# Low parts of the weights on GpSimd, a stacked half k tile, and a new order of the queues, in a state-space and FP4 feed-forward kernel

### What does this kernel compute?

```python
def reference(x, W_in, conv_w, conv_b, W_x, W_dt, b_dt, A_log, D, W_out, w_gate, w_up, w_down):
    x = x + attn(layernorm(x), ...)          # x is 4 x 1024 x 256, float32
    x = x + ffn(layernorm(x), ...)
    return x

def attn(x, ...):                            # 256 -> 2 * 512 -> 256
    xi, z = split(x @ W_in.T)
    u = silu(causal_conv4(xi) + conv_b)
    Bm, Cm = split(u @ W_x.T)
    delta = softplus(u @ W_dt.T + b_dt)
    dA, dB = exp(delta * A), delta * Bm      # 16 states
    # over the sequence: h = dA h + u dB;  y = h . C
    return ((y + u * D) * silu(z)) @ W_out.T

def fp4_quant_dequant(x):                    # blocks of 16
    scale = maximum(max(abs(xb)) / 6, 1e-12)
    xn = xb / scale
    return GRID[searchsorted(MID, abs(xn))] * sign(xn) * scale

def fp4_linear(x, w):
    return fp4_quant_dequant(x) @ fp4_quant_dequant(w).T

def ffn(x, ...):                             # 256 -> 704 -> 256
    return fp4_linear(silu(fp4_linear(x, w_gate)) * fp4_linear(x, w_up), w_down)
```

### What was edited?

- The low part of the input weights, of the 12 pieces of the gate and up weights and of the 2 pieces of the down weights is subtracted by GpSimd instead of VectorE. ScalarE makes a second, plain copy of each transposed piece in SBUF (`gu_raw`, `down_raw`), which GpSimd reads; the PSUM bank is free once both copies are made.
- In the down projection the half k tile (64 rows) is stacked: its upper 64 partitions hold the low part of the values, the weights are held twice, and one matmul does the high high and low high products. 17 matmuls a chunk instead of 18, one of them with 64 rows. Rescaling of the 704 columns takes two GpSimd instructions, and the low part two VectorE instructions.
- The second norm: `bn_stats` and `bn_aggr` on VectorE fall away. The residual's instruction also accumulates the row sum, ScalarE makes the negated mean and the sum of squares (two instructions a chunk), GpSimd makes the factor in three instructions instead of four; the factor lacks sqrt(256), which the scales of the quantised values take in.
- The loads: the identity is loaded first and alone; the rest of the constants comes after the input weights and the first pieces, and columns that are never read are not loaded. Loads of a piece, tile or chunk are put elsewhere in SyncE's list.
- The lists of all engines have a new order, with other lags; the pieces of the weights have their own slots. The old and new lists are cut here.

```diff
+        def scaled(q, n):
+
+            return NORM if q == "x" and n >= WX else 1.0
...
         def _(sp):
             sp.dma_start(prm[:], params).then_inc(params_in.sem, 16)
             sp.dma_start(xf[:], x_v[0]).then_inc(xf_in.sem, 16)
-            sp.dma_start(cst[:], consts).then_inc(consts_in.sem, 16)
+            sp.dma_start(ident, consts[:, 0:P]).then_inc(ident_in.sem, 16)
             sp.dma_start(win_raw, w_in_t).then_inc(win_in.sem, 16)
             sp.dma_start(qsrc["x"][:], w_gu_v[0]).then_inc(wx_in.sem, 16)
             sp.dma_start(qsrc["h"][:], w_down_v[0]).then_inc(wh_in.sem, 16)
+            sp.dma_start(cst[:, P:NLOAD], consts[:, P:NLOAD]).then_inc(consts_in.sem, 16)
             sp.dma_start(wbc_t[:], w_bc_t).then_inc(wproj_in.sem, 16)
             sp.dma_start(wout_t[:], w_out_t).then_inc(wproj_in.sem, 16)
...
                     pe.transpose(rest[:, i * P:(i + 1) * P], flat(qsum["h"][:])[:, i * P:(i + 1) * P], ident)
                 pe.transpose(last_but_one, flat(qsum["h"][:])[:, 4 * P:5 * P], ident)
-                pe.transpose(last, flat(qsum["h"][:])[:, 5 * P:FF], ident).then_inc(done.sem, 1)
+                pe.transpose(last, flat(qsum["h"][:])[:, 5 * P:], ident).then_inc(done.sem, 1)
 
             def chunk_hq(k):
                 pe.wait_ge(*q_done["h"].done(WH + k.n))
-                transpose_hq(tr_b[1], tr_b[0][:, 3 * P:4 * P], tr_b[0][0:FLAST, 2 * P:3 * P], hq_ps)
+                transpose_hq(tr_b[1], tr_b[0][:, 3 * P:4 * P], tr_b[0][:, 2 * P:3 * P], hq_ps)
 
             def down(k):
                 pe.wait_ge(*hq_set.done(k.n))
                 if k.n == 0:
                     pe.wait_ge(*wd_set.done(WH - 1))
-                passes = [(hq_hi, wd_hi), (hq_hi, wd_lo), (hq_lo, wd_hi)]
-                for n, (v, w) in enumerate(passes):
-                    for i in range(FK):
-                        last = pe.matmul(ffn_b[1][:, 0:DM], v[:, i, :], w[:, i, :], start=n == 0 and i == 0,
-                                         stop=n == len(passes) - 1 and i == FK - 1)
+                pe.matmul(ffn_b[1][:, 0:DM], hq_hi[0:FLAST, 0, :], wd_lo[0:FLAST, 0, :], start=True, stop=False)
+                for i in range(1, FK):
+                    pe.matmul(ffn_b[1][:, 0:DM], hq_hi[:, i, :], wd_hi[:, i, :], start=False, stop=False)
+                for i in range(1, FK):
+                    pe.matmul(ffn_b[1][:, 0:DM], hq_hi[:, i, :], wd_lo[:, i, :], start=False, stop=False)
+                pe.matmul(ffn_b[1][:, 0:DM], hq_hi[:, 0, :], wd_hi[:, 0, :], start=False, stop=False)
+                for i in range(1, FK):
+                    last = pe.matmul(ffn_b[1][:, 0:DM], hq_lo[:, i - 1, :], wd_hi[:, i, :], start=False, stop=i == FK - 1)
                 last.then_inc(down_ps.sem, 1)
 
             def transpose_gu(i, after_down):
 
                 pe.wait_ge(*q_done["x"].done(i.n))
                 if i.n >= 2:
-                    pe.wait_ge(*wx_set.done(i.n - 2))
+                    pe.wait_ge(*wx_copied.done(i.n - 2))
                 if after_down:
-                    pe.wait_ge(*wd_set.done(after_down - 1))
+                    pe.wait_ge(*wd_copied.done(after_down - 1))
                 for k in range(KD):
                     last = pe.transpose(ffn_b[i.n % 2][:, k * P:(k + 1) * P], flat(qsum["x"][:])[:, k * P:(k + 1) * P], ident)
                 last.then_inc(wx_ps.sem, 1)
...
+            def chunk_mean(k):
+                act.wait_ge(*x1_set.done(k.n))
+                act.activation(x1_mean[:, k.n:k.n + 1], x1_sum[:, k.n:k.n + 1], ACT.Copy, scale=-1.0 / DM).then_inc(mean_set.sem, 1)
+
+            def chunk_squares(k):
+
+                act.wait_ge(*mean_set.done(k.n))
+                if k.n:
+                    act.wait_ge(*stats[1].done(k.n - 1))
+                act.activation(squares[:], xr[k.j][:, k.c, :], ACT.Square, bias=x1_mean[:, k.n:k.n + 1],
+                               accum_out=x1_square[:, k.n:k.n + 1]).then_inc(stats[1].sem, 1)
+
...
-                               scale=-1.0 / TIE).then_inc(q_neg[q].sem, 1)
+                               scale=-scaled(q, n) / TIE).then_inc(q_neg[q].sem, 1)
...
-                act.activation(wgu_hi[:, :, g, o:o + w], src[:, :, 0:w], ACT.Copy).then_inc(wx_hi_set.sem, 1)
+                act.activation(wgu_hi[:, :, g, o:o + w], src[:, :, 0:w], ACT.Copy).then_inc(wx_copied.sem, 1)
+
+            def gu_raw(i):
+
+                g, o, w = gu_place(i.n)
+                src = ffn_b[i.n % 2][:, 0:KD * P].rearrange("p (k n) -> p k n", k=KD)
+                if i.n >= 2:
+                    act.wait_ge(*wx_set.done(i.n - 2))
+                act.activation(wx_raw[i.n % 2][:, :, 0:w], src[:, :, 0:w], ACT.Copy).then_inc(wx_copied.sem, 1)
 
             def copy_down(i):
                 act.wait_ge(*wd_ps.done(i.n))
                 cols = slice(i.n * P, (i.n + 1) * P)
                 act.activation(wd_hi[:, 2:, cols], by_k(ffn_b[1][:]), ACT.Copy)
                 act.activation(wd_hi[:, 1, cols], ffn_b[0][:, 0:P], ACT.Copy)
-                act.activation(wd_hi[0:FLAST, 0, cols], ffn_b[0][0:FLAST, P:2 * P], ACT.Copy).then_inc(wd_hi_set.sem, 1)
+                act.activation(wd_hi[:, 0, cols], ffn_b[0][:, P:2 * P], ACT.Copy).then_inc(wd_copied.sem, 1)
+
+            def down_raw(i):
+
+                if i.n:
+                    act.wait_ge(*wd_set.done(i.n - 1))
+                act.activation(wd_raw[:, 2:, :], by_k(ffn_b[1][:]), ACT.Copy)
+                act.activation(wd_raw[:, 0:2, :], by_k(ffn_b[0][:, 0:2 * P])[:, ::-1, :], ACT.Copy).then_inc(wd_copied.sem, 1)
...
-            def split_win():
-                dve.wait_ge(*win_split.done(0, 1))
-                dve.tensor_tensor(win_lo[:], win_raw, win_hi[:], ALU.subtract).then_inc(win_split.sem, 1)
...
             def residual(k):
                 dve.wait_ge(*o_ps.done(k.n))
                 dve.wait_ge(*xr_in[k.j][k.c].done(k.t // 2))
-                dve.tensor_tensor(xr[k.j][:, k.c, :], xr[k.j][:, k.c, :], tr_b[1][:, 0:DM], ALU.add).then_inc(x1_set.sem, 1)
-
-            def chunk_stats(k):
-                dve.wait_ge(*x1_set.done(k.n))
-                ln_stats(1, k.n, xr[k.j][:, k.c:k.c + 1, :])
+                dve.scalar_tensor_tensor(xr[k.j][:, k.c, :], tr_b[1][:, 0:DM], 1.0, xr[k.j][:, k.c, :], ALU.mult, ALU.add,
+                                         accum_out=x1_sum[:, k.n:k.n + 1]).then_inc(x1_set.sem, 1)
...
             def hq_low(k):
                 dve.wait_ge(*hq_hi_set.done(k.n))
-                dve.tensor_tensor(hq_lo[:], by_k(tr[:, HQ_AT:]), hq_hi[:], ALU.subtract).then_inc(hq_set.sem, 1)
-
-            def wd_low(i):
-                dve.wait_ge(*wd_hi_set.done(i.n))
-                cols = slice(i.n * P, (i.n + 1) * P)
-                dve.tensor_tensor(wd_lo[:, 2:, cols], by_k(ffn_b[1][:]), wd_hi[:, 2:, cols], ALU.subtract)
-                dve.tensor_tensor(wd_lo[:, 1, cols], ffn_b[0][:, 0:P], wd_hi[:, 1, cols], ALU.subtract)
-                dve.tensor_tensor(wd_lo[0:FLAST, 0, cols], ffn_b[0][0:FLAST, P:2 * P], wd_hi[0:FLAST, 0, cols],
-                                  ALU.subtract).then_inc(wd_set.sem, 1)
+                dve.tensor_tensor(hq_lo[:], by_k(tr[:, HQ_AT + P:]), hq_hi[:, 1:, :], ALU.subtract)
+                dve.tensor_tensor(hq_hi[FLAST:, 0, :], tr[FLAST:, HQ_AT:HQ_AT + P], hq_hi[FLAST:, 0, :], ALU.subtract).then_inc(hq_set.sem, 1)
...
-            def gu_low(i):
-                dve.wait_ge(*wx_hi_set.done(i.n))
-                g, o, w = gu_place(i.n)
-                src = ffn_b[i.n % 2][:, 0:KD * P].rearrange("p (k n) -> p k n", k=KD)
-                dve.tensor_tensor(wgu_lo[:, :, g, o:o + w], src[:, :, 0:w], wgu_hi[:, :, g, o:o + w],
-                                  ALU.subtract).then_inc(wx_set.sem, 1)
...
-                dve.memset(q0[j][:].bitcast(F32), 0.0)
-            dve.memset(wd_hi[:, 0, :].bitcast(F32), 0.0)
-            dve.memset(wd_lo[:, 0, :].bitcast(F32), 0.0).then_inc(cleared.sem, 1)
+                last = dve.memset(q0[j][:].bitcast(F32), 0.0)
+            last.then_inc(cleared.sem, 1)
...
+            def chunk_scale(k):
+
+                pool.wait_ge(*stats[1].done(k.n))
+                if k.n:
+                    pool.wait_ge(*normed[1].done(k.n - 1))
+                pool.tensor_tensor(lnt[1][:, 0, :], x1_square[:, k.n:k.n + 1], ln_c[:, 3, 0:1], ALU.add).then_inc(lnfac[1].sem, 1)
+                pool.wait_ge(*lnfac[1].done(k.n, 1))
+                pool.tensor_tensor(lnt[1][:, 1, :], lnt[1][:, 0, :], ln_c[:, 1, 0:1], ALU.pow).then_inc(lnfac[1].sem, 1)
+                pool.wait_ge(*lnfac[1].done(k.n, 2))
+                pool.tensor_tensor(lnt[1][:, 3, :], x1_mean[:, k.n:k.n + 1], lnt[1][:, 1, :], ALU.mult).then_inc(lnfac[1].sem, 1)
...
+            def split_win():
+
+                pool.wait_ge(*win_split.done(0, 1))
+                pool.tensor_tensor(win_lo[:], win_raw, win_hi[:], ALU.subtract).then_inc(win_split.sem, 1)
+
+            def gu_low(i):
+
```

(163 more changed lines are left out.)

971 lines of the change are left out of this document (542 added, 429 removed).

### What does the profiler show before the change?

How to read it: one execution, slowest core, us unless ns; L and a number is a source line. 1 busy time by engine, 2 the same in 40 slices (tenths; PEclk the granted TensorE clock), 3 DMA queues, 4 the chain that set the end, 5 groups by cost and what they waited for, 6 DMA issues and landing times.

```text
span 577.5 us, 10630 instructions
## 1 busy us (share of the span) xinstructions
PE 526.7 (91%) x3318; PEld 468.2 (81%) x3318; DVE 504.7 (87%) x1185; ACT 349.6 (61%) x788; POOL 275.1 (48%) x373
## 2 busy tenths in 40 slices
PE   1667778999999999999999999999999999999885
PEld 1455568879988898989988898889888998899774
DVE  5889897999799988998799979999899879888873
ACT  4367657755696448755785558745865577345331
POOL 1255535634465346634564345633763426644641
PEclk9976999999999999999999999999999999999997
DMA  7120210100000100010000100010000000000000
GB/s 277 54 80 20 73 38 1 46 2 8 12 20 19 56 19 19 19 54 13 20 10 19 56 20 19 19 56 20 19 10 18 21 10 20 20 27 11 20 11 27
DMA packets 16232, 18.55 MB, mean 32 GB/s; under 512 B 1584, under 2 KB 15536, under 8 KB 15920
## 3 DMA queue, kind: packets, MB, share of 16 engines
q1 hardware_dynamic: 16176, 17.87, 9.6%
HBM read 13.67 MB, written 4.19 MB: 31 GB/s over the span
## 4 chain that ended last, share of the span: by engine, by line
PE 75%; DVE 11%; issue 7%; ACT 6%; POOL 1%; ACTq 0%; DVEq 0%; POOLq 0%
PE ffn L481 18%; PE proj L392 13%; PE ffn L503 12%; PE tr L464 8%; PE proj L406 5%; PE y L448 4%; PE tr L456 2%; PE tr L488 2%; PE tr L423 2%; DVE u L1004 2%; PE tr L432 1%; PE tr L434 1%; PE tr L470 1%; ACT hq_hi L818 1%; PE y L450 1%
## 5 line engine op out<-in xcount | busy, mean ns | idle before, releaser
L1437 POOL TENSOR_TENSOR xq_sum<-xq_sum,xq_neg 128x256 f32<-128x256 f32 x44 | 36.6, 831 | 149.4 <-DVE xq_sum L1162 84.8
L812 ACT ACTIVATE sg<-ffn 128x256 f32<-128x256 f32 (+1 forms) x96 | 34.4, 359 | 89.4 <-PE ffn L481 89.2
L1431 POOL TENSOR_TENSOR hq_nrm<-hq_src,hq_inv 128x704 f32<-128x704 f32 x34 | 50.4, 1483 | 48.2 <-DVE hq_inv L1140 48.2
L1004 DVE SCALAR_TENSOR_TENSOR u<-proj,prm,u 128x511 f32<-128x511 f32 (+2 forms) x96 | 70.5, 734 | 2.1 <-ACT u L670 1.6
L1437 POOL TENSOR_TENSOR hq_sum<-hq_sum,hq_neg 128x704 f32<-128x704 f32 x34 | 48.0, 1411 | 35.6 <-DVE hq_sum L1162 35.6
L481 PE MATMUL ffn<-wgu_hi,xq_hi 128*128 128x512 f32 (+1 forms) x192 | 62.0, 404 | 0.8 <-DVE wd_lo L1190 0.8
L464 PE MATMUL tr<-wout_t,yg 128*128 128x256 f32 x256 | 61.0, 381 | 0.0
L392 PE MATMUL proj<-xn_hi,win_hi 128*128 128x512 f32 x128 | 45.4, 437 | 13.9 <-DVE u L1004 4.9
L481 PE MATMUL ffn<-wgu_hi,xq_lo 128*128 128x512 f32 (+1 forms) x192 | 56.5, 375 | 0.0
L481 PE MATMUL ffn<-wgu_lo,xq_hi 128*128 128x512 f32 (+1 forms) x192 | 56.4, 375 | 0.0
L464 PEld LDWEIGHTS tr<-wout_t,yg 128*128 128x128 f32 x256 | 46.2, 190 | 5.0
(11 more groups left out here) (167 smaller groups left out, 1540.8 us busy)
## 6 DMA issues: line engine op xcount, KB each, us to landing
xf<-in_x SPq DMA_DIRECT2D x8, 512.0 KB, 3.7
xr<-in_x SPq DMA_DIRECT2D x32, 128.0 KB, 2.1
out<-xr SPq DMA_DIRECT2D x32, 128.0 KB, 1.7
xq_src<-in_w_gu SPq DMA_DIRECT2D x12, 128.0 KB, 2.0
cst<-in_consts SPq DMA_DIRECT2D x1, 1176.0 KB, 6.4
u<-in_w_in_t SPq DMA_DIRECT2D x1, 1024.0 KB, 8.4
hq_src<-in_w_down SPq DMA_DIRECT2D x2, 352.0 KB, 5.8
wout_t<-in_w_out_t SPq DMA_DIRECT2D x1, 512.0 KB, 9.4
```

The source lines that it names most:

```text
L812: act.activation(sg[:, 256 * g:256 * g + GW[g]], ffn_b[g % 2][:, 0:GW[g]], ACT.Silu).then_inc(sg_set[g].sem, 1)
L1004: dve.scalar_tensor_tensor(dst, proj_b[b][:, 0:TILE - i], param("conv_w")[:, k:k + 1], dst, ALU.mult, ALU.add).then_inc(conv[m].sem, 1)
L1431: pool.tensor_tensor(qnrm[q][:], qsrc[q][:], qinv[q][:].unsqueeze(2).broadcast_to([P, QSH[q], BLK]), ALU.mult).then_inc(q_norm[q].sem, 1)
L1437: pool.tensor_tensor(qsum[q][:], qsum[q][:], qneg[q][:].unsqueeze(2).broadcast_to([P, QSH[q], BLK]), ALU.mult).then_inc(q_done[q].sem, 1)
```

### How fast was the old version?

| | before |
|---|---|
| median of 3 runs | 581.49 us (579.51 to 583.28) |
| the profiled execution's own time | 579.32 us |
| its span in the profile | 577.5 us |
| TensorE matmul busy | 526.7 us, 91% |
| VectorE busy | 504.7 us, 87% |
| ScalarE busy | 349.6 us, 61% |
| GpSimd busy | 275.1 us, 48% |
| chain that ended last, by engine | PE 75%, DVE 11%, issue 7%, ACT 6%, POOL 1% |

### What did the forecast say?

The prediction took TensorE to bound the middle and VectorE to pace the start; 3.8 us from the saved matmuls plus 7 us from the start made 10.8 us, so 570.5 us, range 561 to 581.

### Did it help?

Change in run time: +5.3%.

The changed kernel takes 611.62 us (median of 4 runs, 610.16 to 616.76) against 581.55 us, a ratio of 1.053 (95% interval 1.046 to 1.061): 5.3% slower. Its profiled execution has a span of 609.1 us.

The account below looks back on a forecast made before the run.

Parts of the forecast that it names:

- the new order of the lists: All queues: named as a risk; if TensorE waits 0.5 us in each of 32 chunks, 16 us more, about 587 us.
- work taken from VectorE gives nothing in the middle: Middle of the kernel: TensorE, busy 99.03 of 100 us, is the bound, so relieving VectorE there gains nothing.
- The matmul saved: Down projection: one matmul of 18 fewer, 0.12 us each, gives 3.8 us over 32 chunks.
- The start: First 120 us: VectorE paces TensorE; relieving it by near 11 us gains 7 us for the whole start.
- The first projection: Start: comes about 2 us earlier because the input weights' load now precedes most constants.
- GpSimd's low part: Start: the input weights' low part takes some 5 us on GpSimd instead of 2.3.
- The second norm on ScalarE: Each chunk: the norm passes through ScalarE three times, a risk of leaving TensorE waiting.

### Why was the prediction wrong?

The forecast was 570.5 us, 10.8 us faster: 3.8 us from one matmul less in each down group and 7 us from relieving VectorE in the start. The kernel became 30 us slower (611.6 us). The main cause is the new place of two small instructions on VectorE's list, worth 12 to 20 us, with a matmul on 64 partitions second, worth 6 to 14 us; each is worth more once the other is mended.

**The place of q0f (the main cause).** The forecast named the new order of the lists as a risk, priced at 0.5 us a chunk, said of no stage what would run beside it, and put it at nothing in the sum. This is the step that failed. q0f are two small products of VectorE in each tile (16x512 and 16x64, in `start_factors`). The new list moved them from ahead of the two scans that fill z_hi and z_lo to behind them, where GpSimd multiplies z_hi and z_lo. There each waits until GpSimd's instruction has ended: 1.42 us instead of 0.67, and 1.30 instead of 0.21. Moved back alone in the changed kernel they gave 12.7 us (611.6 to 598.9), and 20.2 us (605.6 to 585.4) where the 64-partition matmul had been mended too; the late place put into the kernel before cost 16 us (580.8 to 596.6). The 20.2 us compare two groups of runs; against each group's kernel before they are 18.

The forecast also said that work taken from VectorE gives nothing in the middle, since TensorE is busy for 99 of 100 us. That average says nothing of time added at one place. In the kernel before the chain of waits runs through TensorE there nearly all the way; with the 1.84 us of waiting (2.72 instead of 0.88 us) it goes through VectorE for 22 to 25 us of each tile of 65 (from 238 to 260 us, for one), q0f among them; and with q0f ahead of the scans and the 64 rows mended it has long stretches of TensorE alone again (226 to 285 us). Not all time on VectorE counts so: the sums of the second norm put back on it changed nothing (605.6 to 607.2 us). ScalarE waits for the late q0f as well (3.9 us over 6 tiles); it is not on the chain there, but no run tried the late place without GpSimd beside it.

The start is shorter by 5 to 7 us with q0f moved back. How much of that is the waiting is open. In the changed kernel the granted clock was 0.83 from 120 to 150 us (1.00 before), and 0.50 from 130 to 135 us, after 10 us in which TensorE was busy for 7.1. The late q0f alone does not bring this about, since the clock was 1.00 there with all 128 partitions and q0f still late:

```profile
120.00:150.00 30.00, 27.16 (x158) 23.55 (x158) 27.12 (x60) 21.45 (x55) 17.27 (x21) 1.00 0.07 24
```

(The columns are start:end, length, busy us and instructions of PE, PEld, DVE, ACT and POOL, granted clock, DMA share, GB/s.)

**The matmul saved (second cause).** One of 18 matmuls falls away, 0.12 us each: forecast minus 3.8 us. Among the 17 left one has 64 partitions, and the forecast gave it the cost of the others. Its weights were not loaded under the matmul ahead, nor the next ones under it: 0.31 and 0.79 us where 0.12 and 0.60 are usual, so the group takes 2.41 us instead of 2.13, which over 32 chunks is plus 9 us and not minus 3.8. On all 128 partitions it takes 2.04 us. That change of rows was worth 6.0 us in the changed kernel (611.6 to 605.6), because VectorE's stretch hid the rest (with q0f late, 0.8 us a tile came back of the 1.5 us that four groups have), and 13.5 us once q0f was back at its place (598.9 to 585.4). One 64-partition matmul put into the kernel before made it 14 us slower (580.8 to 595.2).

**The start.** Forecast: VectorE relieved by about 11 us, 7 of them gained. This step failed too: the start became 14 us longer, and 6 us longer with both faults mended. The low parts and sums did leave VectorE, but what came in their place took much of it back. Up to the first chunk's down values (hq_hi) the busy times are, in the kernel before, in the changed one, and in the one with q0f and the rows mended:

```profile
0.00:130.62 130.62, 94.21 (x504) 76.86 (x504) 111.97 (x277) 80.73 (x184) 55.70 (x84) 0.92 0.20 65
0.00:144.58 144.58, 101.89 (x503) 84.36 (x503) 109.73 (x254) 89.22 (x214) 74.20 (x100) 0.86 0.17 56
0.00:136.37 136.37, 95.54 (x503) 79.20 (x503) 106.09 (x254) 88.98 (x214) 75.04 (x100) 0.91 0.18 59
```

VectorE has 2.2 us less to do in the changed kernel and 5.9 us less in the mended one, not 11, while ScalarE has some 8 us more and GpSimd 19. And the lower load did not shorten the start: even with q0f and the rows mended, the first chunk's down values are ready at 136 us and not at 131. The pieces of the weights go around all engines, and TensorE has new waits. Those of the changed kernel in the first 160 us have

```profile
PE ffn L550 <- POOL xq_sum L1665: 4.9, 3, 2.4
PE ffn L513 <- ACT wd_raw L913: 1.9, 1, 1.9
```

the second being the new copy itself. The kernel before has 0.8 us for the first, and 2.7 us of waits for VectorE's own low parts of the weights (`wgu_lo`, `wd_lo`), which are gone. The first projection was to come 2 us earlier through the loads. It comes at 16.79 us, before at 16.44, so this term gave nothing. From the timeline of the changed kernel:

```profile
9.37 1.91 ACT L717 ACTIVATE win_hi<-u 128x2048 fp32r<-128x2048 f32 x1 [6.43 <-DMA u<-in_w_in_t]
...
11.18 2.07 ACT L692 ACTIVATE xf<-xf,lnt 128x256 f32<-128x256 f32 x4
11.35 4.53 POOL L1639 TENSOR_TENSOR win_lo<-u,win_hi 128x2048 fp32r<-128x2048 f32 x1 [2.54 <-ACT win_hi L717]
...
13.39 1.94 PE L410 MATMUL proj<-cst,xf 128*128 128x128 f32 x8 [13.39 <-ACT xf L692]
```

The weights land earlier (7.2 us from issue instead of 8.4), but their copy now stands ahead of the norm on ScalarE, whose factors are ready at 8.8 us and wait until 11.18, where the kernel before began the norm at 8.79. The projection then waits for the normed values (xn_lo, done at 16.69). GpSimd's low part takes 4.53 us, close to the 5 that were forecast, but it is done at 15.88 and holds up nothing. Why the start stays 6 us longer was read from these traces and not tried piece by piece.

**The second norm on ScalarE.** The forecast took it for a risk through its latency. In the new order it costs nothing on balance (607.2 us with the sums back on VectorE, 605.6 without). With the old lists, and the mean at the place that I gave it in ScalarE's list, it cost 37 us (624.6 against 587.5); in the trace with the old lists and the 64 rows ScalarE waits 29.8 us in 210 for the residual.

**What adds up.** Mending both faults brings 611.6 to 585.4 us, 26 of the 30 us. The 1.1% that stays against the kernel before (interval 0.7 to 1.6%) is not in the middle, where a tile repeats after 63.3 us (before 63.2 to 63.6). In the profiled execution of the mended kernel the down values (hq_hi) of the first chunk come 6 us later than before, those of chunk 24 still 6 us, and those of the last 10 us. That execution took 590.1 us, 4.7 more than its median, and its granted clock is 0.83 from 550 to 560 us where the kernel before has 1.00; so most of the last 4 us need not be the kernel's own. The 6 us of the start are about what remains in the medians (5.8 us), and which of the moved stages holds them was not separated.

### What carries over to other kernels?

When a change reorders lists, look for each stage of VectorE with two SBUF operands and ask what GpSimd runs at its new place: two small instructions cost 12 to 20 us of some 600 here. Average busy shares name the bound of a stage only if the stretch is one stage: read the chain of waits over one whole period, and count matmuls beside their busy time. A matmul on 64 partitions among full ones was no cheaper here but 0.37 to 0.39 us dearer; if the missing rows can be filled harmlessly, fill them.

### What did the runs show of the hardware that was not expected?

- A matmul with 64 partitions between ones with 128 adds 0.37 to 0.39 us to a group of matmuls of 256 columns each (2.13 to 2.52 us for 18, 2.04 to 2.41 us for 17), in the changed kernel 0.19 us in itself and 0.19 us in those behind it. The Trainium skill, "TensorE: Matmul & The Clock Gate", section "Step-by-step: what each phase is for", says that the engine pulls a weight load ahead of matmuls in flight if the row groups do not conflict or if it goes to the background buffer; in these traces it does so from 128 to 128 partitions, and not from 128 to 64 or back.
- An instruction of VectorE on 16x64 elements took 1.30 us beside GpSimd's 128x512 product and 0.21 us away from it; it ended 0.07 us behind the product, so the wait goes by the length of GpSimd's instruction and not by VectorE's own. GpSimd's second z product took 1.74 us beside q0f and 1.29 us away from it.
- 1.84 us less waiting on VectorE in each tile shortened the tile by 1.5 us where the 64 rows were mended (64.8 to 63.3 us), and left it no longer than in the kernel before.
